# Tiles of 128 positions ordered channel first in banded attention: contiguous scores, GpSimd spreads, V turned on VectorE

### What is the reference?

```python
# x: (8, 1024, 512) f32; H = 16 heads, D = 32, W_SIZE = 128; 32 experts
xn = layernorm(x)
q = (xn @ Wq.T + bq).reshape(b, H, s, D)      # no transpose: a head is 64 rows of tokens,
k = (xn @ Wk.T + bk).reshape(b, H, s, D)      # a position is 1 of 16 channels of 32 of one token
v = (xn @ Wv.T + bv).reshape(b, H, s, D)
mask = (j >= i - 128) & (j < i + 128)
probs = softmax(where(mask, q @ k.T, 0.0) * D ** -0.5)
att = (probs @ v).transpose(0, 2, 1, 3).reshape(b, s, 512)
logits = xn @ w_router;  top1 = argmax;  gate = softmax(logits)[top1]
# each token goes to its first expert, up to 320 per expert
ffn = xn + gate * ((silu(xn @ w_gate[e]) * (xn @ w_up[e])) @ w_down[e])
out = x + att + ffn
```

### Which lines change?

A tile's 128 positions are ordered by channel first (four channels of a group, four groups, eight tokens). GpSimd spreads q and now k too from landing buffers into tiles of 128 contiguous positions (16 spreads a round in place of 4 copies of q); scores, mask and probabilities are contiguous. V is projected like q and k, channels on partitions, taken by ScalarE, and turned by two VectorE transposes; its trip through DRAM is gone. The third copy of q's and k's parts is a third set of four transfers from `stage` rather than one transfer of what landed. The chunks of V come before k's, k's end a step later. The positions of an output tile are permuted, so its load, store and second store are four transfers each.

```diff
-    CHUNKS = [[("q", 0), ("q", 1)], [("q", 2), ("q", 3)], [("k", 0), ("k", 1)], [("k", 2), ("k", 3)],
-              [None, None], [("v", 0), None], [("v", 1), None], [None, None]]
+    CHUNKS = [[("q", 0), ("q", 1)], [("q", 2), ("q", 3)], [("v", 0), ("v", 1)], [("k", 0), ("k", 1)],
+              [("k", 2), ("k", 3)], [("v", 2), None], [("v", 3), None], [None, None]]
+    SPREADS = [[], [], [], [], [("q", 0), ("q", 1)], [("q", 2), ("q", 3), ("q", 4), ("q", 5)],
+               [("k", 0), ("k", 1), ("k", 2), ("q", 6)],
+               [("k", 3), ("k", 4), ("k", 5), ("k", 6), ("k", 7), ("q", 7)]]
...
-                e.matmul(p_score[:, n % 2, 0:nj * P],
-                         qn[:, row + T * TT:row + (T + 1) * TT, :].rearrange("p t c -> p (t c)"),
-                         ks[q % 2][:, :, row + first * TT:row + (first + nj) * TT], start=True,
+                row = g * NT
+                e.matmul(p_score[:, n % 2, 0:nj * P], qn[:, row + T, :],
+                         kn[:, row + first:row + first + nj, :], start=True,
                          stop=True).then_inc(*scored.one(s, g))
...
                 e.tensor_tensor_reduce(
-                    prob[:, n % SR, 0:CH * w].rearrange("p (t c) -> p c t", c=CH),
-                    p_score[:, n % 2, 0:CH * w].rearrange("p (c t) -> p c t", c=CH),
-                    mask[:, :, m_lo:m_lo + w], 1.0, 0.0, ALU.mult, ALU.max,
-                    row_max[:, q % 2, T, g:g + 1]).then_inc(*masked.one(s, g))
+                    prob[:, n % SR, 0:nj * P], p_score[:, n % 2, 0:nj * P], mask[:, m_lo:m_lo + nj * P], 1.0, 0.0,
+                    ALU.mult, ALU.max, row_max[:, q % 2, T, g:g + 1]).then_inc(*masked.one(s, g))
...
             def project(job):
-                    if what == "v":
-                        m = e.matmul(p_proj[:, r, :], xt[:, a, k, f * P:(f + 1) * P], wt[:, 2, b, k, :],
-                                     start=i == 0, stop=i == len(terms) - 1)
-                    else:
...
+            def turn_v(q, h):
+                if h == 0:
+                    e.wait_ge(*v_taken.at(("v", q, KT - 1)))
+                if q >= 2 and h == 0:
+                    e.wait_ge(*weighed.at((q - 2) * NT + NT - 1))
+                e.transpose(vn[:, q % 2, :, 2 * h * D:2 * (h + 1) * D].rearrange("p t (g d) -> p g t d", d=D),
+                            stage_v2[:, h, :].rearrange("p (g t d) -> p g t d", g=2, d=D)).then_inc(*v_made.one(q, h))
...
-            def copy_q(q, j):
...
+            def spread(what, q, T):
+                land, landed, tiles, done = ((q_land, q_in, qn, q_spread) if what == "q" else
+                                             (k_land, k_in, kn, k_spread))
+                if T == 0:
+                    e.wait_ge(*landed.at(q))
                 if q:
+                    last = T if what == "q" else min(T + 1, NT - 1)
+                    e.wait_ge(*scored.at((q - 1) * NT + last, QH - 1))
+                dst = tiles[:].rearrange("p (g t) (c n) -> p g t c n", g=QH, c=C4)[:, :, T]
+                src = land[:].rearrange("p c (g t) n -> p g t c n", g=QH)[:, :, T]
+                e.tensor_copy(dst, src.bitcast(F32)).then_inc(*done.one(q, T))
...
+            def move(what, q):
+                e.wait_ge(*proj_taken.at((what, q, KT - 1)))
+                dst, landed, done, parts = ((q_land, q_in, q_spread, (0, 1, 0)) if what == "q" else
+                                            (k_land, k_in, k_spread, (0, 0, 1)))
+                if q:
+                    e.wait_ge(*done.at(q - 1, NT - 1))
+                for row, part in enumerate(parts):
+                    for c4 in range(C4):
+                        e.dma_start(dst[row * D:(row + 1) * D, c4].bitcast(F32),
+                                    stage[c4 * D:(c4 + 1) * D, part].rearrange("p n f t -> p n (f t)").bitcast(F32)
                                     ).then_inc(*landed.one(q))
...
             def late_load(b, t):
-                e.dma_start(late_place[r], sum_rows[tt * P:(tt + 1) * P, :]).then_inc(*late_in[r].one(b, t))
+                for c4 in range(C4):
+                    e.dma_start(late_place[r][c4 * FT:(c4 + 1) * FT, :],
+                                tile_rows(sum_rows, tt)[c4]).then_inc(*late_in[r].one(b, t))
...
             def late_store(b, t):
-                e.dma_start(out_rows[tt * P:(tt + 1) * P, :], ao[:, t, :]).then_inc(*out_stored[t].one(b))
-                e.dma_start(base_rows[tt * P:(tt + 1) * P, :], ao[:, t, :]).then_inc(*base_stored[t].one(b))
+                for rows, stored in ((out_rows, out_stored), (base_rows, base_stored)):
+                    for c4 in range(C4):
+                        e.dma_start(tile_rows(rows, tt)[c4],
+                                    ao[c4 * FT:(c4 + 1) * FT, t, :]).then_inc(*stored[t].one(b))
```

More of the change, by code:

```diff
@@ L63, in build @@
     TT = P // CH
+    GT = QH * NT
+    C4 = P // D
+    FT = KT * TT
     TPQ = QT // P
@@ L83, in build, with tile_rows @@
     base_rows = nc.dram_tensor("base_rows", [TOK, E], F32, kind="Internal").ap()
-    v_rows = nc.dram_tensor("v_rows", [TOK, E], F32, kind="Internal").ap()
     slot_table = nc.dram_tensor("slot_table", [SLOTS, 2], F32, kind="Internal").ap()
+    def tile_rows(rows, tt):
+        return rows[tt * P:(tt + 1) * P, :].rearrange("(t f c) e -> c f t e", f=KT, c=C4)
     def window(T):
@@ L118, in build @@
     proj_order = [("x", 0), ("x", 1)]
-    proj_order += [(what, 0, f) for what in "qk" for f in range(KT)] + [("v", 0, t) for t in range(TPQ)]
+    proj_order += [(what, 0, f) for what in "qvk" for f in range(KT)]
     proj_order += [("x", 2), ("x", 3)]
@@ L125, in build @@
         for n in range(2):
[L126 to L129, removed]
             if misc_of(s, n):
                 misc_order.append(misc_of(s, n))
+        turns = T == NT - 1 and q + 2 < NQ
+        proj_order += [("x", (q + 2) * TPQ)] if turns else []
+        proj_order += [chunk_of(q, T, n) for n in range(2) if chunk_of(q, T, n)]
+        proj_order += [("x", (q + 2) * TPQ + 1)] if turns else []
         if s == NS - 3:
@@ L186, in build @@
         wr_parts = sb1("wr_parts", [P, KT, 2, NX], F32R)
[L187 to L192, removed]
+        mask = sb1("mask", [P, 3 * P])
+        q_land = sb1("q_land", [96, C4, GT, FT], F32R)
+        qn = sb1("qn", [96, GT, P], F32R)
+        k_land = sb1("k_land", [96, C4, GT, FT], F32R)
+        kn = sb1("kn", [96, GT, P], F32R)
+        stage = sb1("stage", [P, 2, GT, KT, TT], F32R)
         xt = sb1("xt", [P, 2, KT, QT], F32R)
@@ L238, in build @@
         late = sb1("late", [P, E])
-        stage_v = sb1("stage_v", [P, TPQ, E])
+        stage_v = sb1("stage_v", [P, GT, KT, TT])
+        tile_pos = sb1("tile_pos", [P, P])
+        own_pos = sb1("own_pos", [P, 1])
         c1.close()
@@ L254, in build @@
         table_init = prob[:, 0, 0:2 * SLOTS // P].rearrange("p (n two) -> p n two", two=2)
-        late_place = [late[:], stage_v[:, 0, :], stage_v[:, 1, :]]
-        tab_rows = q_land[0:NX, :, :].bitcast(F32).rearrange("n c t -> n (c t)")[:, 0:2 * CAP]
+        stage_v2 = stage_v[:].rearrange("p (two n) f t -> p two (n f t)", two=2)
+        late_place = [late[:], stage_v2[:, 0, :], stage_v2[:, 1, :]]
+        tab_rows = q_land[0:NX].bitcast(F32).rearrange("n c g t -> n (c g t)")[:, 0:2 * CAP]
+        key_pos = prob[:, 1, :].rearrange("p (j c f t) -> p j c f t", j=3, c=C4, f=KT)
         ybank = [p_proj[:, 0, :], p_proj[:, 1, :], p_att[:]]
@@ L268, in build @@
         per_xr = [(e_, r) for e_ in range(NX) for r in range(NR)]
-        const = sem("const", [(n,) for n in range(25)])
+        const = sem("const", [(n,) for n in range(26)])
+        mask_made = sem("mask_made", [(n,) for n in range(4)])
         picked = sem("picked", [(0,)])
@@ L274, in build @@
         weight_in = [sem(f"weight_in{i}", [("w",)], 16, 2) for i in range(3)]
-        bias_v_in = sem("bias_v_in", [(0,)], 16)
         wr_in = sem("wr_in", [(0,)], 16)
-        weight_turned = sem("weight_turned", [(i, k) for i in range(3) for k in range(KT)])
-        weight_hi = sem("weight_hi", [(i, k) for i in range(3) for k in range(KT)])
-        weight_lo = sem("weight_lo", [(i, k) for i in range(3) for k in range(KT)])
+        W_ORDER = (0, 2, 1)
+        weight_turned = sem("weight_turned", [(i, k) for i in W_ORDER for k in range(KT)])
+        weight_hi = sem("weight_hi", [(i, k) for i in W_ORDER for k in range(KT)])
+        weight_lo = sem("weight_lo", [(i, k) for i in W_ORDER for k in range(KT)])
         wr_split = sem("wr_split", [(0,), (1,)])
@@ L293, in build @@
         proj_hi = sem("proj_hi", [(j,) for j in proj_order if j[0] in "qk"])
[L294 to L301, removed]
+        proj_taken = sem("proj_taken", [(j,) for j in proj_order if j[0] != "v"])
+        v_taken = sem("v_taken", [(j,) for j in proj_order if j[0] == "v"])
+        q_in = sem("q_in", per_q, 16, 3 * C4)
+        q_spread = sem("q_spread", [(q, T) for q in range(NQ) for T in range(NT)])
```

(135 more changed lines are left out.)

77 lines of the change are left out of this document (14 added, 63 removed).

### What does the profiler show before the change?

One profiled execution on the slowest core, in us unless ns is written; L12 is line 12 of the kernel. 1 busy time (PEld: TensorE's weight loads), 2 busy tenths in 40 slices (PEclk: granted clock), 3 DMA queues, 4 the chain that ended last, 5 costly groups with the idle time before them and its releaser, 6 DMA issues.

```text
span 2494.0 us, 54705 instructions
## 1 busy us (share of the span) xinstructions
PE 2307.0 (93%) x19764; PEld 2010.7 (81%) x19764; DVE 1896.7 (76%) x5079; ACT 1427.1 (57%) x3790; POOL 1152.1 (46%) x1309
## 2 busy tenths in 40 slices
PE   5999999999999989998999998987999999999998
PEld 4887778877878778877787877876889889898897
DVE  5899988998898988989888899885555555545553
ACT  2666666666666666666666666674344444444442
POOL 3233432444333343344334335225766666666663
PEclk9999999999999999999999999998999999999999
DMA  6444754665565565466446557455656556566561
GB/s 176 110 114 118 195 136 103 158 176 127 124 183 117 128 194 123 110 158 182 119 122 184 116 132 208 95 141 200 214 193 208 189 194 218 179 205 204 184 212 54
DMA packets 359117, 393.02 MB, mean 158 GB/s; under 512 B 170686, under 2 KB 236350, under 8 KB 356800
## 3 DMA queue, kind: packets, MB, share of 16 engines
q1 hardware_dynamic: 336832, 339.30, 49.4%
q0 software_dynamic: 22016, 50.24, 6.1%
HBM read 196.50 MB, written 105.01 MB: 121 GB/s over the span
## 4 chain that ended last, share of the span: by engine, by line
PE 59%; DVE 25%; issue 5%; DMA 3%; SPq 3%; ACT 2%; POOL 2%; DVEq 0%; POOLq 0%; ACTq 0%
DVE prob L995 13%; PE p_proj L400 11%; PE p_score L579 9%; PE p_turn L579 9%; PE p_proj L599 7%; PE p_turn L495 6%; PE p_att L599 3%; PE p_score L481 3%; DVE neg_max L1007 3%; PE p_proj L397 3%; PE p_att L514 3%; PE p_misc L436 2%; SPq L1393 2%; DVE den L975 2%; PE p_misc L558 2%
## 5 line engine op out<-in xcount | busy, mean ns | idle before, releaser
L720 ACT ACTIVATE prob<-prob,neg_max 128x384 f32<-128x384 f32 (+1 forms) x1024 | 593.3, 582 | 242.4 <-DVE neg_max L1007 237.9
L995 DVE CUSTOM_DVE_ANT_0 prob<-p_score,mask 128x384 f32<-128x384 f32 x768 | 575.1, 823 | 91.6 <-PE p_score L481 91.2
L495 PE MATMUL p_turn<-ident,prob 128*128 128x128 f32 x2816 | 438.0, 278 | 63.3 <-ACT prob L720 62.9
L495 PEld LDWEIGHTS p_turn<-ident,prob 128*128 128x128 f32 x2816 | 331.7, 142 | 108.1 <-ACT prob L720 75.9
L400 PE MATMUL p_proj<-xt,wt 128*128 128x256 f32 x3072 | 389.8, 282 | 6.5 <-DVE wt L858 1.9
L400 PEld LDWEIGHTS p_proj<-xt,wt 128*128 128x128 f32 x3072 | 380.4, 190 | 14.7 <-DVE xt L865 10.1
L481 PE MATMUL p_score<-ks,qn 96*128 96x384 f32 (+1 forms) x1024 | 326.5, 384 | 62.2 <-DVE row_max L995 44.3
L1248 POOL TENSOR_TENSOR ao<-far_e,rden 128x128 f32<-128x128 f32 x256 | 94.3, 400 | 584.6 <-DVE far_e L952 584.6
L710 ACT ACTIVATE probT<-p_turn 128x512 f32<-128x512 f32 x448 | 261.9, 585 | 107.2 <-PE p_turn L495 106.0
L579 PE MATMUL p_score<-xe,wsplit 128*128 128x320 f32 x1536 | 254.4, 315 | 3.9 <-DVE hid L1075 2.7
L481 PEld LDWEIGHTS p_score<-ks,qn 96*128 96x128 f32 x1024 | 164.6, 192 | 109.1 <-DVE row_max L995 85.7
(11 more groups left out here) (135 smaller groups left out, 3905.6 us busy)
## 6 DMA issues: line engine op xcount, KB each, us to landing
q_land<-stage SPq DMA_DIRECT2D x512, 64.0 KB, 2.0
ks<-stage SPq DMA_DIRECT2D x512, 64.0 KB, 2.1
wraw<-in_L_ffn_w_gate SPq DMA_DIRECT2D x32, 1024.0 KB, 5.7
wraw<-in_L_ffn_w_up SPq DMA_DIRECT2D x32, 1024.0 KB, 6.6
wraw<-in_L_ffn_w_down SPq DMA_DIRECT2D x32, 1024.0 KB, 5.2
res<-in_L_attn_x SPq DMA_DIRECT2D x64, 256.0 KB, 4.6
sum_rows<-res SPq DMA_DIRECT2D x64, 256.0 KB, 2.6
xn_rows<-xn SPq DMA_DIRECT2D x64, 256.0 KB, 2.9
```

Of the source, the lines that this page charges most:

```text
L495: m = e.transpose(p_turn[:, n % 2, g * P:(g + 1) * P], prob[:, (s * QH + g) % SR, jj * P:(jj + 1) * P], ident[:])
L720: e.activation(row, row, ACT.Exp, bias=neg_max[:, q % 2, T, g:g + 1], scale=SCALE, accum_out=row_sum[:, q % 2, T, g:g + 1]).then_inc(*expe ...
L995: e.tensor_tensor_reduce(prob[:, n % SR, 0:CH * w].rearrange("p (t c) -> p c t", c=CH), p_score[:, n % 2, 0:CH * w].rearrange("p (c t) -> ...
```

### How long did it take before?

| | |
|---|---|
| median of 3 runs | 2500.03 us |
| profiled execution | 2495.89 us, span 2494.0 us, granted clock 0.986 |
| TensorE busy | 2307.0 us (93%), weight loads 2010.7 us (81%) |
| VectorE busy | 1896.7 us (76%) |
| ScalarE busy | 1427.1 us (57%) |
| GpSimd busy | 1152.1 us (46%) |
| DMA | mean 158 GB/s, 393.02 MB |
| chain that ended last | PE 59%, DVE 25%, issue 5%, DMA 3%, SP's queue 3% |
| of it by line | DVE prob L995 13%, PE p_proj L400 11%, PE p_score L481 3% |

### What was expected?

In 32 attention rounds TensorE and VectorE are nearly full, VectorE's masking setting the light steps' pace. Some 3.3 us a round, 105 us, saved less 45 us for late k gave 2440 us, between 2350 and 2535.

### Did it help?

Run time went up by 7.0%.

The changed kernel takes 2678.93 us (median of 4 runs, 2668.23 to 2686.1) beside 2497.71 us for the kernel before (4 runs): 1.0704 times as long, 95% interval 1.0646 to 1.0763. It is 181 us slower. The profiled execution has a span of 2678.8 us.

What follows compares the result with a forecast made beforehand.

Steps and rivals of the forecast that it cites:

- The masking: Attention's light steps: strided write makes masking slow; contiguous, 384 elements take about 550 ns, not 823, saving some 105 us.
- The scores' 50 ns each: Attention scores on TensorE, 393 ns for 384 columns, may lose 50 ns each, 1.6 us a round.
- the bound: Most the attention rounds could save: 4.2 + 1.6 us a round, about 185 us.
- The queue: Rounds writing output tiles: 12 transfers a step instead of 3 overfill it; k 5 to 10 us late in about seven rounds.
- k's longer way: Before each next round's scores: last chunk a step later, 12 transfers, GpSimd spreads at about 1 us; about 12 us.
- The strongest way to the slow side: k late by 4 us every round, 15 in those with output tiles; near 2560 us; slower given 0.25.

### Why was the prediction wrong?

The prediction was a gain of 60 us, to 2440 us, as 105 us saved by a cheaper masking less 45 us for a later k. The kernel became 181 us slower, 2678.93 beside 2497.71 us. The main cause is the number of transfers on SyncE's queue, which issues one behind the other: the load and the two stores of every output tile became four transfers each. With one each put back, which also leaves their rows unpermuted, and all else of the change kept, the kernel took 2466.32 us, 213 us less. With four each, of consecutive rows, put into the kernel before, and nothing else, that took 2645.11 us (one run) beside 2492.42 us, 153 us more. The permuted rows very likely add to it: their transfers left the queue every 0.63 to 0.66 us, those of consecutive rows mostly every 0.47 us. How much of the changed kernel's loss that makes was not tried. The loss falls in seven of the 32 attention rounds, those in which most output tiles are loaded, added and stored (rounds with tiles below), and where the experts begin.

- **The masking: right.** The step was that its excess (823 ns for 384 elements) came from a write with a stride of 16 elements, that 550 ns would be left, and that VectorE set the pace of the steps with little projection work. It fell to 550 ns. The contiguous write alone, in the kernel before, gave 78 us (2415.61 beside 2494.05 us), three quarters of the forecast 105. From the two sizes in that run, 551 and 416 ns, an element costs 1.05 ns; strided it had cost 1.78 ns. The Trainium skill, Vector Engine (DVE) Microarchitecture Reference, section "Measured stream behaviour on trn2", says that VectorE slows down when its destination hops at each element, and gives 1.71 ns a column for hops of 4 KiB and 1.054 ns for contiguous streams; the traces agree that the hops cost and that a contiguous write runs at 1.05 ns; for a step of 64 bytes, which the section does not list, they show 1.78 ns.
- **The scores' 50 ns each: wrong.** Contiguous keys were to save TensorE 50 ns on a score of 384 columns. It went from 393 to 388 ns. As only 1.6 us a round hung on this in the bound, it does not decide.
- **The queue: the mechanism right, its size the step that failed.** The prediction said that 12 transfers a step in place of 3 would overfill the queue, and then charged "5 to 10 us late in about seven rounds" without adding the list up. The sum needed no run: 96 transfers for eight tiles and some 30 others of a round, at the lower of the two prices that it used, 0.64 us, make 81 us of queue in a round of 47 us of work. Measured: 122 transfers with hardly a gap in 79.1 us, TensorE standing still for 24.98 us in one such round, and rounds of 82.1 to 85.3 us, 208 us more in the seven together, 30 us each where 5 to 10 had been put down.
- **Two waits were not in the sum.** GpSimd's list has the addition of a tile ahead of k's spreads, so a late tile holds up k even when k has been issued: with the addition moved behind the spreads the kernel took 2629.37 us (one run), 50 us less. And the experts' third gather stands behind the last stored tile: TensorE waited 35.72 us there (7.3 us before), and with one transfer each the experts began without that wait.
- **k's longer way (a later last chunk, 12 transfers, spreads): as forecast, and small.** Some 12 us were forecast from k's first transfer to the next round's scores, and 11.8 us were seen in a round without tiles. The parts were not as forecast: a spread took 612 ns, not about 1 us. Such a round mostly took its 47 us and sometimes up to 51. The whole change without the four-fold transfers (2466.32 us) is 51 us slower than the contiguous write alone (2415.61 us). In that difference lie k's way, the rounds with tiles that still took 52.6 to 57.2 us (51.2 to 54.4 us with the contiguous write alone), and a lower granted clock behind waits (0.69 in one stretch, below). How it divides among them was not tried.

By the profiles the change comes to this: 24 rounds took 57 us less together, the seven rounds with tiles 208 us more, the start before the first round's sums 3 us more and the stretch from the last round's sums to the end 30 us more, which makes 185 us between the two profiled executions (2494.0 and 2678.8 us). So the gain was there, and it was outweighed in seven rounds of 32 and where the experts begin. What the contiguous masking is worth depends on the kernel around it: 78 us alone in the kernel before, but with the strided write put back into the changed kernel with one transfer per tile only some 25 us were lost (2490.96 us, one run, beside 2466.32 us, the median of five that spread over 30 us).

The strongest way to the slow side was put as k coming late by 4 us in every round and by 15 in those with tiles, 2560 us. Its own numbers, 100 us in 25 rounds and 105 us in seven less the 105 us saved, make 2600 us. In rounds with tiles it was about 30 us, in the others usually nothing.

### What carries over to other kernels?

Before splitting transfers on a queue that is fed in order, count them for the busiest stretch, not for the average one, and multiply by the time from one issue to the next: a list that is longer than the stretch's work can set its length, up to the item that the next work needs. Then follow what stands behind the delayed item in every engine's list, since an engine that waits for something unimportant holds back the important work behind it. A change of layout that makes one operation contiguous should be priced with the transfers that restore the order at the end; whether the same gain can be had without them was not tried here, since the contiguous write alone left V in another order.

The Trainium skill, DMA: Bandwidth & Descriptors, section "Rules for kernel authors", advises one transfer over 128 partitions rather than two to halves of them. The runs agree with the advice: the same bytes in four transfers of 32 partitions each cost the kernel before 153 us. The section's reason is the DMA engines that the halves share; what the trace shows here is a full issuing queue, while the DMA engines were busy for 0.60 of such a round.

### What did the runs show of the hardware that was not expected?

- On SyncE's queue the time from one transfer to the next did not follow the size, and it differed with the order of the rows: medians of 0.63 to 0.66 us for 64 KB of an output tile with permuted rows, 0.47 us for 64 KB of consecutive rows, 0.63 us for 128 KB of k (12 in 7.54 us) and about 0.5 us for 256 KB of consecutive rows (the changed kernel's stores to `sum_rows` and `xn_rows`).
- Short waits can cost more than their length. In one round of the kernel with one transfer per tile, TensorE waited 1.42 and 2.02 us shortly before a chunk of 24 projection matmuls, which then took 4.63 us; such a chunk took 2.99 us where there was no wait. The granted clock (the column behind GpSimd's) was 0.69 in that stretch, that is partly at 1.2 and partly at 2.4 GHz, and 1.00 on both sides:

```profile
598.80:604.40 5.60, 3.52 (x42) 2.75 (x42) 5.23 (x12) 2.18 (x6) 4.34 (x8) 1.00 0.19 51
604.40:609.90 5.50, 5.41 (x33) 5.41 (x34) 3.51 (x11) 1.66 (x6) 0.00 (x0) 0.69 0.00 0
609.90:624.10 14.20, 14.20 (x155) 12.73 (x152) 12.82 (x52) 10.86 (x34) 1.48 (x4) 1.00 0.32 70
```

- GpSimd spread 512 elements, read in runs of 32, in 612 ns, 1.2 ns an element, where its old copy, whose source stepped 1 KB at every element, had taken 1992 ns for 1024, 1.95 ns an element.
